# Starting layer 1's routing inside its attention, and filling three pauses of TensorE with unread products

**Profiler page.** One profiled execution on the slowest core, in us unless ns is written; L12 is line 12 of the kernel. 1 busy time (PEld: TensorE's weight loads), 2 busy tenths in 40 slices (PEclk: granted clock), 3 DMA queues, 4 the chain that ended last, 5 costly groups with the idle time before them and its releaser, 6 DMA issues.

```text
span 1220.0 us, 17829 instructions
## 1 busy us (share of the span) xinstructions
PE 1057.3 (87%) x6290; PEld 644.8 (53%) x6290; DVE 767.0 (63%) x2233; ACT 473.0 (39%) x905; POOL 358.8 (29%) x399
## 2 busy tenths in 40 slices
PE   6889999988879996899899799999999997199980
PEld 5336666654544443643676456666644554067660
DVE  1757777767866667786486545565667777544334
ACT  1445656551014443255223224333244443065533
POOL 0050000001162245612134231200232765536661
PEclk9989999995559998599799899999999998599995
DMA  7082000012000001100000443334200001331116
GB/s 183 11 304 84 1 1 1 1 34 53 0 1 1 1 2 32 80 1 0 1 1 7 100 99 77 71 70 86 55 1 6 32 30 39 110 126 34 34 44 216
DMA packets 36164, 61.91 MB, mean 51 GB/s; under 512 B 5969, under 2 KB 20408, under 8 KB 34994
## 3 DMA queue, kind: packets, MB, share of 16 engines
q1 hardware_dynamic: 31474, 52.33, 15.9%
q0 software_dynamic: 4608, 8.50, 2.1%
HBM read 40.40 MB, written 21.45 MB: 51 GB/s over the span
## 4 chain that ended last, share of the span: by engine, by line
PE 59%; issue 16%; DVE 12%; ACT 4%; DMA 4%; POOL 3%; SPq 2%; DVEq 0%; POOLq 0%; ACTq 0%
PE bank L1147 6%; PE bank L534 5%; PE bank L412 5%; PE bank L455 5%; PE bank L1088 4%; PE bank L1158 3%; PE bank L597 3%; PE bank L441 2%; PE bank L448 2%; PE bank L1104 2%; DVE nmax L1946 2%; DMA big_a<-gates 2%; ACT att L1297 2%; PE bank L392 2%; PE bank L553 1%
## 5 line engine op out<-in xcount | busy, mean ns | idle before, releaser
L1088 PE MATMUL bank<-big_b 128*128 128x512 f32 x288 | 139.3, 608 | 0.0
L1946 DVE TENSOR_REDUCE nmax<-bank 128x16 f32<-128x1024 f32 x64 | 78.4, 1225 | 56.3 <-PE bank L540 38.3
L1608 POOL TENSOR_SCALAR xn<-xw,mean,rstd 128x128 f32<-128x128 f32 x64 | 51.1, 806 | 185.7 <-PE bank L515 92.2
L1495 ACT ACTIVATE att<-bank 128x512 f32<-128x512 f32 (+1 forms) x72 | 42.9, 596 | 145.7 <-PE bank L1088 145.3
L1776 POOL DMA_INDIRECT expert_outs<-big_a,big_b x80 | 77.7, 972 | 57.8 <-DVE big_a L2619 35.0
L1104 PEld LDWEIGHTS bank<-big_b,att 128*128 128x128 f32 (+1 forms) x576 | 74.3, 195 | 35.4 <-issue 19.3
L2491 DVE TENSOR_TENSOR att<-att,bank 128x512 f32<-128x512 f32 (+1 forms) x72 | 49.3, 684 | 61.5 <-PE bank L1104 58.7
L1104 PE MATMUL bank<-big_b,att 128*128 128x128 f32 (+1 forms) x576 | 79.4, 281 | 6.8 <-DVE xw L1889 4.1
L1889 DVE SCALAR_TENSOR_TENSOR xw<-bank,tg,xw 128x128 f32<-128x128 f32 (+3 forms) x80 | 43.0, 537 | 58.9 <-PE bank L455 47.1
L1763 POOL DMA_INDIRECT expert_rows<-xw,big_b x64 | 63.2, 988 | 52.2 <-DVEq L2044 35.3
L1297 ACT ACTIVATE att<-bank 128x1024 f32<-128x1024 f32 x64 | 62.0, 1021 | 40.9 <-PE bank L576 40.9
(11 more groups left out here) (409 smaller groups left out, 2227.4 us busy)
## 6 DMA issues: line engine op xcount, KB each, us to landing
big_a<-gates SPq DMA_DIRECT2D x14, 1024.0 KB, 9.8
expert_rows<-big_b SPq DMA_DIRECT2D x1, 5240.0 KB, 20.2
expert_outs<-big_b SPq DMA_DIRECT2D x1, 4096.0 KB, 32.3
big_a<-expert_outs SPq DMA_DIRECT2D x6, 512.0 KB, 7.8
big_a<-expert_rows SPq DMA_DIRECT2D x1, 2620.0 KB, 14.9
xw<-in_x SPq DMA_DIRECT2D x1, 2048.0 KB, 11.1
big_a<-in_mask SPq DMA_DIRECT2D x2, 1024.0 KB, 12.8
big_b<-in_w_in SPq DMA_DIRECT2D x1, 2048.0 KB, 7.9
```

What stands on the lines that cost most here:

```text
L1088: mm = nc.tensor.matmul(bank[2 * (n % 3) + k][:, :], w13[:, k, c * 128:(c + 1) * 128], xnT_all[:, g * GW:(g + 1) * GW], start=True, stop=True)
L1608: ins = nc.gpsimd.tensor_scalar(xn[:, b % 2, j], x[:, t], mean[:, t:t + 1], rstd[:, t:t + 1], SUB, MUL)
L1946: nc.vector.tensor_reduce(nmax[:, j], psum[:, 2048:3072].rearrange("p (h t) -> p h t", t=T), AX.X, MAX, negate=True).then_inc(s.free, 1)
```

**Old kernel.**

- median of 3 runs: 1221.88 us (1214.22 to 1222.55)
- profiled execution: 1221.97 us, span 1220.0 us, mean granted TensorE clock 0.903
- PE (TensorE) busy: 1057.3 us, 87% of the span
- DVE (VectorE) busy: 767.0 us, 63%
- ACT (ScalarE) busy: 473.0 us, 39%
- POOL (GpSimd) busy: 358.8 us, 29%
- chain that ended last: PE 59%; issue 16%; DVE 12%; ACT 4%; DMA 4%; POOL 3%

**Reference program.**

```python
x = x + tanh(g_xattn[1]) * _L1_xattn_ref(ctx, ctx, _layernorm(x), mask, Wv, Wk, Wq)
x = x + tanh(g_ffn[1])   * _L1_ffn_ref(_layernorm(x), proj, C1, Win1, Wout1, C2, Win2, Wout2)
x = x + tanh(g_xattn[2]) * _L2_xattn_ref(_layernorm(x), ctx, w_sim, b_sim, W_qv, b_qv)
x = x + tanh(g_ffn[2])   * _L2_ffn_ref(_layernorm(x), ...)      # 16 experts, top 4
...
def _L1_ffn_ref(x, proj, C1, Win1, Wout1, C2, Win2, Wout2):
    a = entmax15(layernorm_noaffine(x @ proj))     # 16 logits of each token, sorted, prefix sums, threshold
    g1 = a @ C1
    h = gelu(cp_mumoe(x, g1, Win1, Wout1))
    g2 = a @ C2
    return cp_mumoe(h, g2, Win2, Wout2)
def cp_mumoe(x, gate, Win, Wout):
    z = (concat([x, ones]) @ Win) * gate           # [.., 64]
    return z @ Wout.T
```

**Change tried.** Layer 1's routing: within the attention VectorE now computes LayerNorm statistics of the first two quarters of tiles (turns 5, 6 and 9, 10), GpSimd normalises them, TensorE turns them to features and makes their logits (turns 7 to 9 and 11 to 13), and VectorE runs the first quarter's entmax (turns 11 to 14); its thresholds follow the last turn. The other three quarters run within the eight feed-forward turns, the last quarter's LayerNorm and the features and logits of groups 4 to 7 too. GpSimd's clearing of buffers and its rows for the similarity move into the attention.

At three places TensorE gets products of a bf16 identity with a 512-wide operand into a bank that nothing reads: 6 in the first turn of layer 2's similarity attention, 8 in layer 2's experts ahead of their first down product, 14 ahead of layer 3's experts, once the token rows have been scattered. The second of layer 3's key products, issued in the similarity attention, moves ahead of `attended`.

```diff
@@ TensorE, layer 1's attention
+                def early_features(n):
+                    pe.wait_ge(r_xn, 2 * n + 2)
+                    if n:
+                        pe.wait_ge(front_sems.xT_evac, n)
+                    if 2 * n == QT:
+                        pe.wait_ge(front_sems.lg_evac, 1)
+                    for j in range(2):
+                        mm = nc.tensor.transpose(bank[6][:, S + j * 128:S + (j + 1) * 128], xq[:, 2 * n + j], ident[:, :])
+                    mm.then_inc(front_sems.xT, 1)
+                def early_logits(q):
+                    pe.wait_ge(front_sems.xT_evac, QT // 2 * (q + 1))
+                    for j in range(QT):
+                        t = QT * q + j
+                        mm = nc.tensor.matmul(bank[6][:, S + j * E1:S + (j + 1) * E1], xnT_all[:, t * 128:(t + 1) * 128],
+                                              proj1, start=True, stop=True)
+                    mm.then_inc(front_sems.lg, 1)
+                def early(b, place):
+                    for q, first_turn in enumerate(EARLY_TURNS):      # (7, 11)
+                        n = 2 * (b - first_turn) + place
+                        if 0 <= n < QT // 2:
+                            early_features(QT // 2 * q + n)
+                        elif n == QT // 2:
+                            early_logits(q)
...
                     for b in range(B):
+                        early_read(b - 1)
                         maxima_transposes(b)
...
                             to_features(b + 2)
+                        early(b, 0)
...
                         weighted(b)
+                        early(b, 1)
@@ TensorE, layer 1's feed-forward part
-                features(0)
-                features(1)
-                for g in range(NG - 1):
-                    logits(g)
-                    if g + 2 < NG - 1:
-                        features(g + 2)
-                pe.wait_ge(front_sems.xT_evac, NG - 1)
+                rank1(0)
                 gate_transposes(0)
-                rank1(0)
                 gates(0, first=True)
-                turn(0, first=True)
-                turn(1, second=True)
-                with pe.Fori(2, NG - 1) as g:
+                first_turn()
+                second_turn()
+                for g in range(2, NG):
                     turn(g)
-                turn(NG - 1, last=True)
                 outputs(NG - 1)
@@ TensorE, layer 2's similarity attention, its experts, and layer 3's experts
                             layer3_gates()
+                            warm_array(6, 3)
                         probability_transposes(g)
                         if g + 1 < NG:
                             features(g + 1)
+                        if g == 0:
+                            layer3_keys(1)
                         attended(g)
...
                         weight_transposes(g)
-                        if g == 0:
-                            layer3_keys(1)
                         pooled(g)
...
+            def warm_array(n, at):
+                for _ in range(n):
+                    nc.tensor.matmul(bank[at][:, :], identb[:, :], negI[:, :], start=True, stop=True)
...
+                    if n == LAG:
+                        pe.wait_ge(m.hc_read, NG)
+                        warm_array(8, 6)
                     if n >= LAG:
                         down(n - LAG)
...
             pe.wait_ge(dma_w[2], 2 * 16)
+            pe.wait_ge(dma_slots, SLOTTED)
+            warm_array(14, 7)
             experts3()
@@ VectorE, layer 1's attention (q0, q1, q2: quarters of tiles)
                     for b in range(B):
                         split(b)
...
+                        if b == 5:
+                            step(nc.vector.drain())
+                            moments_of(q0)
+                        if b == 6:
+                            better_root(q0)
+                            better_root(q0)
...
+                        if b == 11:
+                            first_quarter.moments()
+                        if b == 12:
+                            first_quarter.largest()
+                            first_quarter.removed(0)
+                        if b == 13:
+                            first_quarter.smallest()
+                            first_quarter.differences()
+                        if b == 14:
+                            first_quarter.squares()
+                            first_quarter.scaled()
                         if b + 1 < B:
                             maxima(b + 1, 0)
                         if b:
                             output(b - 1)
                         if b + 1 < B:
                             values(b + 1)
...
                             maxima(b + 1, 1)
+                    moments_of(q2)
+                    first_root(q2)
                     added(B - 2)
+                    first_quarter.thresholds()
                     output(B - 1)
                     added(B - 1)
+                    for _ in range(3):
+                        better_root(q2)
+                    nc.vector.drain().then_inc(stats_ready, 1)
@@ VectorE, layer 1's feed-forward part
+                rank1(0)
+                quarter[1].moments()
                 quarter[1].variances()
-                quarter[0].thresholds()
                 quarter[1].sorted()
+                rank1(1)
+                rank2(0)
                 quarter[1].deltas()
-                rank1(0)
+                output(0)
                 quarter[1].thresholds()
+                rank2(1)
+                dve.wait_ge(layer_done, 3)
+                moments_of(last_quarter)
+                first_root(last_quarter)
...
+                rank1(2)
+                quarter[2].moments()
                 quarter[2].variances()
                 quarter[2].sorted()
+                output(1)
+                rank1(3)
+                rank2(2)
                 quarter[2].deltas()
...
@@ GpSimd, layer 1's attention
+                    if n == 1 and b in (6, 7, 8):
+                        pool.wait_ge(s.xn, b + 1)
+                        similarity_rows(b - 6)
+                    if n == 1 and b in (10, 14):
+                        early_norms((b - 10) // 4)
+                    if n == 1 and b == 10:
+                        cleared()
```

More of the change, by code:

```diff
@@ L678, in last_logits, with early_read @@
                     logits(xnT[:, 0, 0:S], bank[2][:, 0:16])
+                def early_features(n):
[21 more added lines that the diff above has]
+                            early_logits(q)
+                def early_read(b):
+                    for q, first_turn in enumerate(EARLY_TURNS):
+                        n = 2 * (b - first_turn) + 1
+                        if 0 <= n < QT // 2:
+                            pe.wait_ge(front_sems.xT_evac, QT // 2 * q + n + 1)
+                        elif n == QT // 2 + 1:
+                            pe.wait_ge(front_sems.lg_evac, q + 1)
                 def layer1():
@@ L881, in rank2, with outputs @@
                     return mm
-                def outputs(g, first=False):
+                def outputs(g):
                     pe.wait_ge(r_z2s, g + 1)
-                    if not first:
+                    if g in (0, 2, 3):
+                        pe.wait_ge(front_sems.xT_evac, PAIRS + (2, 0, 3, 4)[g])
+                    if g:
                         pe.wait_ge(r_o_read, g)
@@ L890, in outputs, with next_gates, first_turn, second_turn @@
                     mm.then_inc(r_o, 1)
-                def turn(g, first=False, second=False, last=False):
+                def next_gates(g):
+                    gate_transposes(g)
+                    rank1(g)
+                    gates(g)
+                def first_turn():
+                    pe.wait_ge(r_z1s, 1)
+                    hidden(0, 0)
+                    gate_transposes(1)
+                    hidden(0, 1)
+                    features(4)
+                    rank1(1)
+                    gates(1)
+                    rank2(0, 0)
+                    rank2(0, 1).then_inc(r_z2, 1)
+                    logits(4)
+                def second_turn():
+                    pe.wait_ge(r_z1s, 2)
+                    hidden(1, 0)
+                    features(5)
+                    hidden(1, 1)
+                    outputs(0)
+                    logits(5)
+                    rank2(1, 0)
+                    rank2(1, 1).then_inc(r_z2, 1)
+                    pe.wait_ge(front_sems.lg_evac, 3)
+                    next_gates(2)
+                def turn(g):
                     pe.wait_ge(r_z1s, g + 1)
                     hidden(g, 0)
[L895 to L899, removed]
+                    outputs(g - 1)
+                    if g + 1 < NG:
                         gate_transposes(g + 1)
@@ L903, in turn @@
                     hidden(g, 1)
-                    if first:
-                        logits(NG - 1)
-                    if not last:
+                    if g in (2, 3):
+                        features(g + 4)
```

(187 more changed lines are left out.)

172 lines of the change are left out of this document (91 added, 81 removed).

**Forecast.** VectorE's quarter-by-quarter routing was taken to bound the front, with TensorE at half clock, and TensorE the attention. Gains of 8 (layer 1) + 3 + 3 + 1 (fillings) = 15 us gave 1206.5 us, 8 times in 10 between 1191 and 1219.

**After the run.** Change in run time: +1.6%.

The changed kernel takes 1241.57 us (median of 10 runs, 1232.21 to 1244.15) beside 1220.46 us for the kernel before; the ratio is 1.0165, 95% interval 1.0136 to 1.0193, so about 20 us slower. The profiled execution took 1238.77 us, its span is 1236.9 us.

The account below looks back on a forecast made before the run.

Parts of the forecast that it names:

- First hidden product at 492 plus the attention's growth of 8: Layer 1: first hidden product at 492 plus attention growth, against 517; extra TensorE and VectorE work grows the attention 8 us.
- the 25 us that were to go from the front: Between layer 1's attention and turns: the shorter front saves 25 us, but layer 1 gains only 8, ending near 575.
- 75 us from the first hidden product to the last rank product: Layer 1's turns: VectorE needs about 55 us before the last two groups have gates, then some 20; before, 66.
- The fillings give 3 + 3 + 1 us: Filling products keep the clock: 3 us at layer 2's start, 3 ahead of the last layer's experts, 1 third place.
- The way to the other side: VectorE's insertions stretch the attention 18 us, routing starves TensorE in turns, clock drops; fillings only repay that: 1226 us.

**Why the prediction was wrong.**

The prediction was 1206.5 us, 8 times in 10 between 1191 and 1219, with 0.6 on faster by over 1% and 0.07 on slower by over 1%. Measured were 1241.57 us, 20 us slower. The main cause: in the eight feed-forward turns the routing of the last three quarters sits in the in-order queues of VectorE and ScalarE with results that the next gates and the next Gelu need at once, so one queue waits for another. The turns took 113.5 us instead of 65.4. With as many VectorE instructions but no engine waiting for the routing (all gates from the first quarter's thresholds, ScalarE's three roots left out) they took 86.7 us, and the whole kernel 1215.25 us instead of 1241.57. The other 21 us of the turns' growth remain when no routing runs in them at all, so even without the waits the early routing gains nothing: the kernel before with the fillings alone took 1209.92 us.

- **First hidden product at 492 plus the attention's growth of 8.** Right. From the last product of the attention's softmax shift to the first hidden product it is 15.2 us instead of 40.2, so the 25 us that were to go from the front did go. The attention, from the first to the last product of that shift, took 120.0 us instead of 110.0; in the five other runs with the new routing in it, it took 116.8 to 118.4 us, so the 8 us were well estimated. The first hidden product came at 496.2 and not at 500 or later because this execution reached the attention 5.8 us earlier.
- **75 us from the first hidden product to the last rank product: 55 us in which VectorE gets the gates of the last two groups ready, and 20 us for these two turns.** This is the step that failed, by 38 us. The transposes of these gates began after 78.2 us, of which VectorE was busy for only 46.6, and what follows took 35.3 us, at a mean clock of 0.67. So the work was not counted too small. It was treated as a load that has to fit, and it is a chain. VectorE finished a turn's rank product, then did deltas, an output and thresholds, GpSimd squared, and only then could TensorE transpose the gates: 9.8 us in a row before the gates of group 4, with TensorE idle for 7.70 us of it. With no engine waiting any more, halving VectorE's work in the turns (28.27 us instead of 56.21) changed them by 0.1 us. The same work in another order, deltas and thresholds ahead of the next rank products for two of the quarters, gave 1228.10 us.
- **Which chain it is was at first misread after the result too.** Gates that take the first quarter's thresholds, so that none waits for later ones, gave 1230.36 us, with the turns still at 106.7 us: ScalarE then stood 5.20 us at a root with the next Gelu behind it. Only with both waits gone did the turns shrink to 86.7 us.
- **What else the turns received was counted for VectorE at most.** The last quarter's LayerNorm was in its 55 us; TensorE's features and logits of four groups were put at nothing, and so was a LayerNorm for layer 2 that now comes a turn later. Without any routing the turns still took 86.6 us, 21 us more than before the change, 6.7 of them in the last turn, where TensorE waits 3.88 us for the normalised tiles of layer 2.
- **The fillings give 3 + 3 + 1 us.** Right in kind, a little low: alone on the kernel before, with the moved key product, they took it to 1209.92 us, ratio 0.9924, about 9 us. The start of layer 2 gave most of it: from the last rank product to the attention's first residual there it is 14.2 us instead of 21.1, so 6.9 us where 3 were counted, at clock 1.00 where it had fallen to 0.50. How much of this is the moved key product was not measured alone.
- **The way to the other side** named both a stretched attention, by 18 us, and starved turns with a lower clock. The attention grew by 7 to 10. The turns did starve, and the mean clock fell to 0.77 over 80 us of them; filling the three waits with unread products gave 1234.80 us, so half clock behind them is about 7 us of the loss. The Trainium skill's page "TensorE: Matmul & The Clock Gate" (HAM oscillation) describes a kernel with waits, for DMA there, between its bursts of products, after which each burst starts slow. The trace agrees: the hidden products behind the 7.70 us wait took 2.08 us instead of 1.13.

The sum in the two profiled executions: 25.0 us gained between attention and turns, 10.4 behind the last rank product, and 5.8 ahead of the attention; lost are 10.0 us in the attention and 48.1 in the turns. That is a loss of 16.9, and the spans differ by 16.9. What made the 5.8 us is not shown: the six runs with the new routing reached the attention's first shift between 361.0 and 364.8, the two without it at 365.0 and 366.8.

**What to carry to other kernels.**

Work that is moved off a serial front onto engines that look half idle must be checked as a chain: for each result ask in which queue it is produced, what stands ahead of it there, what stands behind the instruction that waits for it, and how many turns lie between its making and its use. Here routing that nobody waited for cost 0.1 us in eight turns, and the same routing with the queues waiting for it 26.8 us (ScalarE's table loads among them), in idle time and in the lower clock of the engine that was the limit. Filling a pause of TensorE with unread products gave back time where TensorE's own work behind the pause was the limit (the start of layer 2), and left the waits themselves as they were (the turns).

**What the runs showed of the hardware.**

Some small VectorE instructions took several times as long beside GpSimd's and ended with them. In the attention of the changed kernel, while GpSimd prepares the rows for the similarity, the timeline of all engines has:

```profile
397.90 1.07 POOL L1825 CAST big_a<-big_a 32x1024 bf16<-32x1024 f32 x1
...
398.10 0.89 DVE L2001 SCALAR_TENSOR_TENSOR lnt<-lnt 128x8 f32<-128x8 f32 x1
...
402.35 2.13 POOL L1827 TENSOR_TENSOR big_a<-big_a 32x1024 f32<-32x1024 f32 x1
...
402.53 1.98 DVE L2008 TENSOR_SCALAR rstd<-lnt 128x8 int32<-128x8 int32 x1
```

An operation on 128x8 elements takes 1.98 us and ends within 0.03 us of GpSimd's (404.51 and 404.48); the same line took 0.17 us at 518.63, with GpSimd idle. TensorE's wait behind it (1.90 us, before 406.27) is one of the places where the attention grew. The Trainium skill's page "SBUF — State Buffer" (Terms) says that VectorE and GpSimd arbitrate for one pair of ports, which is held for the whole instruction while the loser blocks. The common end of both instructions agrees with that; no run here moved GpSimd's work away to show what it costs in all.
